# Two attention loops in other orders: score products ahead of the output product, the turned maxima in another bank, the output turned and added in other places

### What does this kernel compute?

```python
x = x + _L0_xattn_ref(_layernorm(x), ctx_1024, ctx_1024, ...)   # no mask
x = x + _L0_ffn_ref(_layernorm(x), gate_w, expert_w)            # top-1 of 8
x = x + _L1_xattn_ref(_layernorm(x), ctx_1024, ctx_1024, ...)   # causal
x = x + _L1_ffn_ref(_layernorm(x), ...)                         # top-2 of 8
# inside each attention, per sequence and head:
scores = jnp.einsum('bhqd,bhkd->bhqk', Q, K) / scale
attn = jax.nn.softmax(scores, axis=-1)
out = jnp.einsum('bhqk,bhkd->bhqd', attn, V)
return out.transpose(0, 2, 1, 3).reshape(B, Tq, D) @ Wo + bo
```

### What does the change do?

In the first attention the turned maxima move from bank 7 to a spare part of the bank of the turned output (bank 6), the turning of the maxima moves up to stand behind the first half of the turned scores, the second pair of plain scores goes ahead of the output product, and `add` goes behind the second reduction; the banks of the leading scores change with it. In the causal attention the turning of the maxima moves to the same place, `turn_normalised` and its copy move behind the second pair of plain scores, `project_out` moves behind `turn_output`, `normalise` moves behind the first reduction, and `add`, `stats` and `aggregate` are done a turn later.

```diff
--- before.py
+++ after.py
@@ -670,8 +670,8 @@
             neg_max, max_parts, max_t, probs_pair, probs, o_t, rec, o_n, o_nt, cleared = tiles
 
             s_banks, lead_banks, st_bank, o_bank, ot_bank, m_bank = (
-                banks[:, 0:1024], banks[:, 2 * 512:4 * 512] if causal else banks[:, 5 * 512:7 * 512], bank[2:2 + ST], bank[5], bank[6], bank[7])
-            max_bank = m_bank[:, 0:T // 2].bitcast(BF16)
+                banks[:, 0:1024], banks[:, 2 * 512:4 * 512] if causal else banks[:, 4 * 512:6 * 512], bank[2:2 + ST], bank[5], bank[6], bank[7])
+            max_bank = (m_bank[:, 0:T // 2] if causal else ot_bank[:, 2 * T:2 * T + T // 2]).bitcast(BF16)
 
             if causal:
                 r_bank = bank[4]
@@ -774,7 +774,10 @@
                 def turn_maxima(n):
                     pe.wait_ge(split_s, n + 1)
                     pe.wait_ge(mt_s, n)
-                    pe.wait_ge(y_s, earlier(n - 2))
+                    if causal:
+                        pe.wait_ge(y_s, earlier(n - 3))
+                    else:
+                        pe.wait_ge(norm_s, earlier(n - 2))
                     pe.transpose(max_bank, max_parts[n % 2][:].rearrange("q a r -> q (a r)"), ident4[:, 0, :]).then_inc(mt_ps, 1)
 
                 def scores_t(n, u):
@@ -782,7 +785,7 @@
                     buf, t = columns(n)
                     if u == 0:
                         pe.wait_ge(mt_s, n + 1)
-                    if causal and n == 0 and u == 0:
+                    if n == 0 and u == (0 if causal else 1):
                         pe.wait_ge(max_s, AHEAD * PAIRS)
                     k = n * NC + u * 2
                     pe.wait_ge(exp_s, earlier(k + 2 - ST))
@@ -820,13 +823,16 @@
 
                     pe.wait_ge(ot_s, n + 1)
                     pe.wait_ge(norm_s, n)
+                    if not causal:
+                        pe.wait_ge(mt_s, min(n + 3, B))
                     for a in range(2):
                         mm = pe.transpose(ot_bank[:, a * T:(a + 1) * T], o_t[n % 2][:, a * T:(a + 1) * T], ident[:])
                     mm.then_inc(ot_ps, 1)
 
                 def turn_normalised(n):
                     pe.wait_ge(norm_s, n + 1)
-                    pe.wait_ge(mt_s, min(n + 3, B))
+                    if causal:
+                        pe.wait_ge(mt_s, min(n + 4, B))
                     pe.wait_ge(y_s, n)
                     pe.transpose(m_bank[:, 0:T], o_n[n % 2][:], ident[:]).then_inc(on_ps, 1)
 
@@ -880,7 +886,9 @@
                         top1.queries(pe, LAST)
                     if seq(n):
                         scores_t(n, 0)
-                    if seq(n - 2):
+                    if seq(n + 1):
+                        turn_maxima(n + 1)
+                    if not causal and seq(n - 2):
                         turn_normalised(n - 2)
                     for bt in BATCHES if causal else ():
                         if n == bt.counts():
@@ -891,16 +899,16 @@
                     if seq(n - 1):
                         mix(n - 1, 2)
                         mix(n - 1, 3)
-                    if seq(n - 2):
-                        project_out(n - 2)
                     if seq(n + AHEAD):
                         scores(n + AHEAD, 1)
+                    if causal and seq(n - 2):
+                        turn_normalised(n - 2)
+                    if not causal and seq(n - 2):
+                        project_out(n - 2)
                     if seq(n):
                         scores_t(n, 1)
                     if seq(n - 1):
                         turn_output(n - 1)
-                    if seq(n + 1):
-                        turn_maxima(n + 1)
                     for bt in BATCHES if causal else ():
                         if n == bt.scores():
                             score_rows(bt)
@@ -980,7 +990,9 @@
                         exponential(n, 0)
                     if causal and seq(n + 2):
                         high(n + 2)
-                    if seq(n - 2):
+                    if seq(n + 1):
+                        keep_maxima(n + 1)
+                    if not causal and seq(n - 2):
                         keep_normalised(n - 2)
                     for bt in BATCHES if causal else ():
                         if n == bt.counts():
@@ -1002,6 +1014,8 @@
                         top1.query_parts(act, LAST)
                     if causal and n == REST:
                         top1.query_second(act, LAST)
+                    if causal and seq(n - 2):
+                        keep_normalised(n - 2)
                     if seq(n - 1):
                         keep_output(n - 1)
                     for bt in BATCHES if causal else ():
@@ -1010,9 +1024,6 @@
                                 apply(bt, b)
                     if seq(n):
                         exponential(n, 2)
-                    if seq(n + 1):
-                        keep_maxima(n + 1)
-                    if seq(n):
                         exponential(n, 3)
                     for bt in BATCHES if causal else ():
                         for b in range(bt.count):
@@ -1232,7 +1243,11 @@
                 if causal:
                     dve.wait_ge(no_s, len(both) + 1)
                 for n in range(-AHEAD, END):
-                    if seq(n - 2):
+                    if causal and n - 3 == B - G:
+                        dve.wait_ge(top1.biased, NG)
+                    if causal and seq(n - 3):
+                        add(n - 3)
+                    if not causal and seq(n - 2):
                         normalise(n - 2)
                     if seq(n + AHEAD):
                         reduce_pair(n + AHEAD, 0)
@@ -1247,12 +1262,8 @@
                         top1.query_rest(dve, LAST)
                     if causal and seq(n + 2):
                         low(n + 2)
-                    if causal and n - 2 == B - G:
-                        dve.wait_ge(top1.biased, NG)
-                    if not causal and seq(n - 2) and (n - 2) % G == 0:
-                        dve.wait_ge(biased, (n - 2) // G + 1)
-                    if seq(n - 2):
-                        add(n - 2)
+                    if causal and seq(n - 2):
+                        normalise(n - 2)
                     for bt in BATCHES if causal else ():
                         if n == bt.applies(0):
                             deviation(bt)
@@ -1262,12 +1273,16 @@
                             locate(bt, 0)
                     if seq(n + AHEAD):
                         reduce_pair(n + AHEAD, 1)
+                    if not causal and seq(n - 2) and (n - 2) % G == 0:
+                        dve.wait_ge(biased, (n - 2) // G + 1)
+                    if not causal and seq(n - 2):
+                        add(n - 2)
                     if n == -1:
                         dve.wait_ge(max_s, AHEAD * PAIRS)
                         dve.memset(o_bank[:, 0:2 * T], 0.0).then_inc(zero_s, 1)
-                    if causal and seq(n - 2):
-                        stats(n - 2)
-                        aggregate(n - 2)
+                    if causal and seq(n - 3):
+                        stats(n - 3)
+                        aggregate(n - 3)
                     for bt in BATCHES if causal else ():
                         if n == bt.scores():
                             choose(bt, 0)
```

### Where does the old version spend its time?

One profiled execution on the slowest core, in us unless ns is written; L12 is line 12 of the kernel. 1 busy time (PEld: TensorE's weight loads), 2 busy tenths in 40 slices (PEclk: granted clock), 3 DMA queues, 4 the chain that ended last, 5 costly groups with the idle time before them and its releaser, 6 DMA issues.

```text
span 723.4 us, 22952 instructions
## 1 busy us (share of the span) xinstructions
PE 615.3 (85%) x8205; PEld 467.0 (65%) x8205; DVE 483.1 (67%) x1287; ACT 378.4 (52%) x900; POOL 338.5 (47%) x593
## 2 busy tenths in 40 slices
PE   2888399999988999997998898989659999999970
PEld 1565277777664445454666666667449899999960
DVE  2777578888835766766778888887645765555535
ACT  3788167777672354443666665566425444444430
POOL 3666322222322444442343566666536887555550
PEclk9999689999999999998999999999859999999995
DMA  7468827664762155687224432300112222222219
GB/s 184 129 195 196 204 54 154 147 149 135 231 117 77 45 237 164 221 277 286 70 54 111 113 94 75 80 25 24 33 50 57 76 79 72 63 61 68 57 37 345
DMA packets 65407, 87.66 MB, mean 121 GB/s; under 512 B 11528, under 2 KB 52752, under 8 KB 65296
## 3 DMA queue, kind: packets, MB, share of 16 engines
q1 hardware_dynamic: 55736, 74.84, 37.4%
q0 software_dynamic: 4352, 8.99, 3.9%
q10 hardware_dynamic: 5208, 2.36, 1.2%
HBM read 43.99 MB, written 41.96 MB: 119 GB/s over the span
## 4 chain that ended last, share of the span: by engine, by line
PE 60%; DVE 16%; issue 6%; ACT 3%; DMA 2%; SPq 0%; DVEq 0%; POOL 0%; ACTq 0%; POOLq 0%
PE bank L1810 12%; PE bank L814 8%; PE bank L1818 6%; PE bank L1664 5%; PE bank L835 4%; PE bank L769 4%; PE bank L795 4%; DVE nm L1059 4%; PE bank L798 3%; PE bank L752 3%; PE bank L824 2%; PE bank L831 2%; DMA kk<-results 1%; DVE e0ch L1633 1%; PE bank L1798 1%
## 5 line engine op out<-in xcount | busy, mean ns | idle before, releaser
L929 ACT ACTIVATE pr<-bank 128x512 f32<-128x512 f32 x256 | 154.3, 604 | 99.9 <-PE bank L798 99.6
L1059 DVE TENSOR_REDUCE nm<-bank 128x8 f32<-128x1024 f32 x128 | 155.5, 1220 | 17.4 <-PE bank L769 14.0
L1810 PE MATMUL bank<-exxt,qq 128*128 128x128 f32 (+1 forms) x864 | 110.6, 279 | 1.1 <-ACT exxt L1851 0.7
L1810 PEld LDWEIGHTS bank<-exxt,qq 128*128 128x128 f32 (+1 forms) x864 | 102.0, 186 | 2.3 <-ACT exxt L1851 1.1
L814 PE MATMUL bank<-pr,wide_values 128*18 128x128 f32 x2048 | 84.6, 285 | 0.0
L1783 POOL DMA_INDIRECT results<-exy,exre x72 | 72.0, 1000 | 25.1 <-issue 25.0
L795 PE MATMUL bank<-qq,kk 48*128 48x128 bf16 x1024 | 76.7, 223 | 2.7 <-ACT pr L929 2.7
L798 PE MATMUL bank<-mt,pick 64*128 64x128 bf16 x1024 | 76.7, 223 | 0.0
L1664 PE MATMUL bank<-e0ch,expert_w 128*128 128x512 f32 x128 | 69.1, 622 | 7.8 <-DVE e0ch L1633 7.8
L1889 DVE TENSOR_TENSOR exhi<-bank,exsi 128x384 f32<-128x384 f32 x72 | 40.1, 557 | 50.1 <-PE bank L1810 43.3
L1299 POOL TENSOR_SCALAR_AFFINE_SELECT pr<-pr 128x1024 f32<-128x1024 f32 x32 | 34.9, 1090 | 80.7 <-ACT pr L929 80.7
(11 more groups left out here) (246 smaller groups left out, 1132.6 us busy)
## 6 DMA issues: line engine op xcount, KB each, us to landing
sorted_in<-values SPq DMA_DIRECT2D x25, 715.0 KB, 6.1
kk<-k_parts SPq DMA_DIRECT2D x64, 96.0 KB
qq<-q_parts SPq DMA_DIRECT2D x64, 96.0 KB
exx<-sorted_in SPq DMA_DIRECT2D x72, 65.0 KB
kk<-k_parts SPq DMA_DIRECT2D x64, 64.0 KB
qq<-q_parts SPq DMA_DIRECT2D x64, 64.0 KB
k_parts<-pj_parts SPq DMA_DIRECT2D x8, 384.0 KB, 3.4
q_parts<-pj_parts SPq DMA_DIRECT2D x8, 384.0 KB, 3.7
```

The lines of the kernel that those rows point to most:

```text
L929: act.activation(probs[c], st_bank[(n * NC + c) % ST][:], ACT.Exp, scale=scale).then_inc(exp_s, 1)
L1059: dve.tensor_reduce(neg_max[n % 2][:, u * 2 * C4:(u + 1) * 2 * C4], score_banks(n, u).rearrange("q (h k) -> q h k", k=T), AX_X, ALU.max, n ...
L1810: mm = pe.matmul(to[q.p][0:fn, f * T:(f + 1) * T], own_w[q.p][:, w0 + f0:w0 + f0 + fn], x, start=True, stop=True)
```

### What were the times without the change?

| what | value |
|---|---|
| median of 3 runs | 721.15 us (719.52 to 721.55) |
| profiled execution, its own time | 725.18 us |
| its span | 723.4 us |
| PE busy | 615.3 us (85%), 8205 matmul instructions |
| DVE busy | 483.1 us (67%) |
| ACT busy | 378.4 us (52%) |
| chain that ended last | PE 60%, DVE 16%, issue 6%, ACT 3% |
| `reduce_pair` (L1059), DVE | 128 x 1220 ns = 155.5 us, first start 80.1, last 500.2 us |
| stretch 132 to 165 us (first attention) | PE 32.77 of 33.00 us, DVE 26.57 us, ACT 23.72 us |
| stretch 370 to 440 us (causal attention) | PE 62.07 of 70.00 us, DVE 59.18 us, ACT 45.12 us |

### Faster or slower?

New time over old: 0.9865, so faster.

| | kernel before | changed kernel |
|---|---|---|
| median | 721.35 us (719.52 to 721.65) | 710.6 us (709.44 to 714.4) |
| ratio, 95% interval | | 0.9865 (0.9823 to 0.9908) |
| profiled execution, its span | 725.18 us, 723.4 us | 709.63 us, 707.9 us |
| one turn of the first attention | 3.91 us | 3.97 us |
| four turns of the causal attention, TensorE's granted clock undisturbed | 22.69 us | 21.38 us |

What follows compares the result with a forecast made beforehand. It took TensorE as nearly back to back in the first attention, and VectorE's routing steps and TensorE as last by turns in the causal loop. 721.15 - 1.6 + 3 = about 722.5 us, between 711 and 731.

Steps and rivals of the forecast that it cites:

- slower as the likeliest side: Whole kernel: chance 0.38 for slower by over 0.3%, against 0.34 for faster and 0.28 for within 0.3%.
- The first attention: First attention loop, TensorE nearly back to back with the same instructions: -0.05 us a turn x 32, about -1.6 us.
- a short wait: First attention: TensorE's wait for the copied output, some 0.1 us a turn, goes.
- half of 0.1 us: First attention: an added change between bf16 and f32 work takes back half of the 0.1 us a turn.
- The new wait in the causal loop: TensorE waits some 0.4 us for normalisation before the second half of turned scores; about +0.1 us a turn, 3 us in all.
- The removed waits as "paid back": Causal loop: the turning's 0.62 us and the additions' 12.8 us of waiting go, but are paid back by the new wait.
- the 12.8 us: Causal loop: time the additions waited in all for the output product, expected to go.
- The rival named: VectorE bounds the causal loop, some 8 of 12.8 us kept, about 712 us; faster by over 0.3% had chance 0.34.

Runs made afterwards that it cites:

- the fastest one: Against the changed kernel: first attention in its old order, causal normalisation in its old place, with maxima, addition and output product still moved; 704.46 us, ratio 0.975.

### Why was the prediction wrong?

I forecast 722.5 us, between 711 and 731, with slower as the likeliest side; measured were 710.6 us, ratio 0.9865 (0.9823 to 0.9908). The main cause of the gain is one that the forecast doesn't have. In the old order two of VectorE's small routing steps met GpSimd's causal mask and lasted 0.75 to 0.89 us and 0.92 us instead of 0.16 and 0.19, each ending within 0.05 us of the mask: 1.3 to 1.5 us in four turns. The new order changes when they start. With the mask taken out of both kernels they took 711.08 and 707.1 us (ratios 0.9856, 0.9802 to 0.9911, and 0.9782, 0.9736 to 0.9827), 4.0 us apart. So some 6.7 of the 10.7 us go with the mask. In the causal loop four turns took 22.69 us before and 21.38 after, and without the mask 21.31 and 20.94, so 0.94 of the 1.31 us saved go with it. Taking the mask out also takes its own 1.09 us out of each turn. But with the mask left in and nothing but the routing steps put ahead of the addition, the kernel before took 711.55 us, ratio 0.9837, about what the whole change brings.

The collision is not gone in the changed kernel. One of the two steps is free there, the other lasts 0.64 us, and a third one, 0.22 to 0.50 us before, lasts 0.66 us. Together some 6 us of held time are left in its loop, of about 9 before. But these cost it less: without the mask its four turns are only 0.44 us shorter, those of the kernel before 1.38 us. Why, the runs don't show.

- **The first attention** (-1.6 us forecast, since TensorE has the same work and loses only a short wait): right that nothing is to be had there, wrong in sign. The usual turn went from 3.91 to 3.97 us, the mean from 3.94 to 3.98. That attention's new order alone gave the ratio 0.9984 (0.9965 to 1.0002). Putting the scores ahead of the product, and nothing else, made a turn 4.05 to 4.14 us: the two then take 0.74 us instead of 0.66, half of the growth, probably for the added change between bf16 and f32 work, which I had put at half of 0.1 us.
- **The new wait in the causal loop** (0.4 us a turn, since the division would end 0.8 us behind the reduction and the second scores be issued in 0.4; +3 us in all, so that the removed waits would be paid back): this step failed first. In the new trace the division ends 0.57 us behind the reduction's end (479.78 to 480.35), and the turning starts 0.58 us behind the scores' start, 0.06 us behind the division. In the whole loop TensorE waits 1.0 us for the division, against 5.6 us before. A small loss was real: with the division, its turning and its copy in their old places four turns took 20.86 us instead of 21.38. But no engine's wait explains it. ScalarE's copy waits 18.5 us in all in the changed kernel and 3.2 us with the three put back, but it still waits 15.9 us without the mask, where four turns take 20.94 us. The steps held by the mask do differ, by 0.91 us in four turns.
- **The removed waits as "paid back"**: the 12.8 us were read from 330 to 490 us. Up to the experts they are 25.0 us, for the drain behind the last scores has 12.2 of them, and I had no term for it. From the last reduction of a first pair to the first expert product it went from 42.0 to 34.8 us, or from the 40.0 us of a kernel with the old causal attention whose execution had less half clock. Without the mask it was 39.5 and 34.3 us, so the drain's gain is not the collision. These 5.2 us, from single executions, are about the 4.0 us that the medians leave without the mask. In a kernel with the old place for the product, doing the addition and its statistics a turn later took the drain from 41.2 to 35.6 us, and moving the product as well left it at 35.8.
- **The rival named** (VectorE bounds the causal loop, 8 of the 12.8 us are kept, 712 us): its time was near by luck, for its reason was wrong. Without the mask the additions of the kernel before still waited 20.7 us, and it took 711.08 us. And the wait for the output product only moved to the scores: when, in a kernel with the turned maxima moved, the addition alone was put behind the second reduction, VectorE's waits for product and scores up to the experts went from 37.6 to 36.3 us, while in the loop its busy time fell by 9.0 us, the granted clock rose from 0.93 to 0.98, and the loop got 9.4 us shorter.
- **What I read past**: the forecast used the starts and waits of the timeline, where the 0.75 us of a step with 4 elements a partition stood as busy time. Busy time was taken as work.

The Trainium skill, "SBUF — State Buffer", section "SBUF: two separate sides", says that a VectorE operation with two SBUF inputs and a GpSimd operation that reads SBUF take one pair of ports in turn, for a whole instruction. The traces agree: the held steps have two such inputs and end with the mask, and an addition with one input in PSUM took its usual 0.29 us inside a mask.

The slow clock is a minor part: filling TensorE's waits in the kernel before removed the half-clock stretches there and gave 0.9979 (0.9952 to 1.0005), and at a like mean granted clock (0.955 to 0.956) the two kernels took 717.5 to 718.8 us and 709.4 us. Left open: why four turns with no routing step held still range from 20.86 to 22.0 us with the order, and how much of the distance between the changed kernel and the fastest one, 0.9851 and 0.975 in one job, is the first attention's.

### What carries over to other kernels?

Look for instructions of one form whose durations differ by a factor: a tiny VectorE step at 0.9 us beside its usual 0.2 was here a wait for another engine that the profile books as busy time, and moving such steps ahead of one addition was worth as much as the whole reordering of the large ones (0.9837 against 0.9865). Look at all such steps after each move: freeing two of them here put a third under the mask (1.08 us instead of 0.22). When a reordering removes a wait, ask which wait takes its place, and compare busy time as well as idle time between the traces. A long total of waits isn't a cost by itself: 20.7 us of waits stayed while the kernel got 10 us faster. Read waits to the end of the stage: half of them here stood in the drain.

### What did the runs show of the hardware?

- VectorE steps with two inputs in SBUF that started inside a GpSimd select of 128x1024 f32 (1.09 us, in place in SBUF) ended within 0.05 us of its end: 0.89 us instead of 0.16, 0.92 instead of 0.19, 0.76 instead of 0.17. One of 128x64 ended up to 0.08 us behind it (0.66 and 1.09 us instead of 0.22). Another GpSimd operation, 128x512 in 1.16 us, held a step too (1.11 us instead of 0.16). Reductions from PSUM stayed between 1.208 and 1.226 us in the kernel before.
- TensorE's granted clock fell to 1.2 GHz for 3.4 us behind a stretch of 3.40 us with 1.82 us of work, with no single wait in it over 0.9 us.
- An f32 product between bf16 scores took, with the score group ahead of it, 0.74 us from first start to the next bf16 scores; product first, then scores, 0.66 us. The first order has one more change of type.
